# State space stage: normalised rows, the casts of B and C, and the two halves of softplus on ScalarE; step size and its product with h on GpSimd

## Chip, core and metric

The kernel runs on one core of a Trainium2 chip. The metric is the device time of one launch in microseconds; lower is better. All times are in us unless marked ns. Engines are named as in the profile: PE (TensorE), DVE (VectorE), ACT (ScalarE), POOL (GpSimd), SP (the queue that issues the DMAs).

## The reference

The input is x, 16 sequences of 512 steps with 128 features. Four blocks are added to it one after the other; the change lies in the first, a selective state space (Mamba) layer, cut here to what matters:

```python
proj = x @ W_in                              # x: layer-normalised rows
raw, gate = jnp.split(proj, 2, axis=-1)
h = silu(causal_conv(raw, conv_w) + conv_b)  # 256 channels, 4 taps
ts, Bmat, C = jnp.split(h @ W_x, [64, 64 + 16], axis=-1)
dt = softplus(ts @ W_dt + b_dt)
A = -jnp.exp(A_log)
dA  = jnp.exp(dt[..., None] * A)
dBu = dt[..., None] * Bmat[:, :, None, :] * h[..., None]
# state = dA * state + dBu over the steps; y = sum over 16 states of state * C
y = (y + h * D) * silu(gate)
x = x + y @ W_out
```

The other blocks (a feed-forward layer with attention inside, a second recurrence, the feed-forward layer again) are untouched.

## The kernel before

The launch is a row of stages, each with its own buffers: `state_space`, `feed_forward`, `normalised_columns`, `projections`, `recurrence`, `outputs`, `feed_forward`. They follow one another, so a stage that ends earlier lets the rest begin earlier.

Only `state_space` is touched. It treats one sequence (called a batch) at a time, with time along the free axis: 256 channels are two tiles of 128 partitions (`ct` 0 and 1), 512 steps are the columns. Each engine has its own instruction list, written out by hand in the order in which it runs; semaphores tie the lists together. An engine waits in order: what is queued behind a waiting instruction waits too. `pipelined` runs `body(post, mid, pre)` with three batches in flight: `mid` is scanned, `pre` (the next one) is prepared, `post` (the one before) is finished. There are 15 bodies that have both a `mid` and a `pre`; batch 0 is prepared with nothing beside it.

A body has 16 steps n, one for each state. In step n PE spreads row n of B over 128 partitions into PSUM (`rows`, L490) and row n of C (`sums`, L495), ACT makes the decays dA = exp(A dt) (`decays`, L309, for step n+2) and copies the C row to SBUF (`c_rows`, L315). For each k = 2n + ct DVE multiplies `dth` (dt times h) with the B row (`inflow`, L378, two ahead of the scan) and scans (L389). POOL multiplies the scanned state with the C row (L292) and PE adds the products up in PSUM (`add_state`, L483). Rings set how far one engine may run ahead: 8 decays, 2 inflows, 8 states, 16 products, 4 C rows. In between, at fixed steps, the batch `pre` is prepared (`prepare`): rows normalised into `z` (L133), turned by PE (L528), convolution (L518), silu, gate, then three products with W_x and W_dt. B and C come out as one 96-row tile, three copies of their 32 rows; DVE splits it into three bfloat16 parts `bc_hi`, `bc_mid` and a rest that lie below one another in `bc3` (step 11). Softplus is written as

```
softplus(u) = max(u, 0) + ln(1 + exp(-|u|))
```

with u copied by ACT (L336, step 12), |u| by DVE (L449, step 13), Exp and Ln by ACT (L339, L341, step 14), and the sum `dt` and the product `dth` by DVE (L453, L457, step 15). The next body begins on DVE with the statistics of a new batch (`norm_statistics`, then `var`, L416), on POOL with its reciprocal root (`power`, L127), and then the first inflow (L378), which needs `dth`.

## Time and profile before

| what | value |
|---|---|
| time, median of 3 runs | 6304.71 us (6299.03 to 6304.88) |
| the profiled execution: its time, its span | 6296.61 us, 6294.5 us |
| busy over the span | PE 79%, DVE 73%, POOL 62%, ACT 56% |
| first 1324 us (the state space stage): busy | DVE 1202.36, PE 952.02, ACT 702.39, POOL 691.97 |
| granted clock of TensorE, whole span | 0.905 |

The span runs from the first to the last instruction; 2.1 us lie around it. Shares of the whole span mix seven stages; the second last line is the stage that is changed. In it the last result of DVE (L408) ends at 1324 us. A granted clock of 1 is the full one of TensorE's two levels.

### The profile page before, as it was taken

What the parts mean: (1) busy time and instruction counts of PE and PEld (TensorE: products, weight loads), DVE (VectorE), ACT (ScalarE), POOL (GpSimd) and SP (SyncE); (2) the same over time, 40 slices, a digit from 0 to 9 for tenths busy, and PEclk for the clock granted to TensorE, in tenths of its full rate; (3) what the DMA queues carried; (4) which work ended last, traced back from release to release, by engine and by line L of the source; (5) the groups of instructions that cost most, each with busy time, mean ns of one, the idle gap of its engine ahead of it and who ended that gap; (6) DMA issues with size and microseconds to landing.
All of it is one profiled execution on the core that took longest, in us unless ns stands there. A gap on an engine that the chain in (4) does not pass through costs nothing. (4 is left out here: it accounts for less than half of the span.)

```text
span 6294.5 us, 115375 instructions
## 1 busy us (share of the span) xinstructions
PE 4993.4 (79%) x33372; PEld 2672.5 (42%) x33372; DVE 4608.0 (73%) x7307; ACT 3510.4 (56%) x6232; POOL 3930.9 (62%) x3099
## 2 busy tenths in 40 slices
PE   5777777757777499986999999999999966667777
PEld 2333333335555233333444444444444434545554
DVE  7999999969898444445777777777777753368987
ACT  4555555523333266655777777777777754423333
POOL 4555555545554222226999999999999965545554
PEclk8889888988888699998999999999999987778888
DMA  0000000000000222222111111111111123300000
GB/s 14 7 7 7 7 6 7 5 16 10 13 10 10 77 73 86 86 87 77 30 29 37 32 31 29 31 40 30 29 30 39 30 55 84 77 18 13 10 13 7
DMA packets 564253, 205.05 MB, mean 33 GB/s; under 512 B 405880, under 2 KB 533050, under 8 KB 563514
## 3 DMA queue, kind: packets, MB, share of 16 engines
q1 hardware_dynamic: 561410, 194.55, 12.5%
q8 instruction: 228, 3.74, 0.2%
q10 hardware_dynamic: 2304, 4.22, 0.2%
q14 instruction: 311, 2.55, 0.1%
HBM read 110.51 MB, written 92.07 MB: 32 GB/s over the span
## 5 line engine op out<-in xcount | busy, mean ns | idle before, releaser
L1499 POOL TENSOR_TENSOR rc_faded<-rc_state,rc_dc 128x768 f32<-128x768 f32 (+1 forms) x2048 | 2128.3, 1060 | 140.6 <-ACT rc_state L1592 27.8
L1532 DVE TENSOR_TENSOR rc_arg<-rc_faded,rc_ps 128x768 f32<-128x768 f32 (+1 forms) x2048 | 1397.2, 682 | 598.8 <-PE rc_ps L1623 598.8
L1592 ACT ACTIVATE rc_state<-rc_arg 128x768 f32<-128x768 f32 (+1 forms) x2048 | 1177.9, 621 | 554.6 <-DVE rc_arg L1532 554.6
L292 POOL TENSOR_TENSOR ss_prod<-ss_state,ss_c_all 128x512 f32<-128x512 f32 x512 | 659.1, 1298 | 539.3 <-ACT ss_c_all L315 287.0
L1623 PE MATMUL rc_ps<-rc_delta,rc_kt 32*128 32x256 f32 x8192 | 735.3, 428 | 183.3 <-DVE rc_delta L1522 110.2
L680 POOL TENSOR_TENSOR f_pv<-f_s,f_v 128x2048 f32<-128x2048 f32 x128 | 576.1, 4501 | 249.6 <-ACT f_s L719 249.3
L1614 PE MATMUL rc_ps<-rc_state,rc_kq 128*32 128x256 f32 x8208 | 654.7, 391 | 0.5 <-ACT rc_state L1592 0.5
L945 PE MATMUL f_ps<-f_qk,f_ident 128*128 128x256 f32 x2048 | 567.2, 439 | 97.4 <-DVE f_qk L825 94.8
L389 DVE TENSOR_TENSOR_SCAN ss_state<-ss_dA,ss_ps 128x512 f32<-128x512 f32 x512 | 618.9, 1211 | 0.5
L483 PE MATMUL ss_ps<-ss_prod,ss_ident 128*128 128x512 f32 x1024 | 553.4, 671 | 0.0
L1632 PE MATMUL rc_ps<-rc_ident 128*128 128x128 f32 x3072 | 547.9, 301 | 0.0
L945 PEld LDWEIGHTS f_ps<-f_qk,f_ident 128*128 128x128 f32 x2048 | 444.0, 222 | 233.5 <-DVE f_qk L825 156.7
L1632 PEld LDWEIGHTS rc_ps<-rc_ident 128*128 128x128 f32 x3072 | 401.1, 190 | 318.7 <-issue 318.7
L1623 PEld LDWEIGHTS rc_ps<-rc_delta,rc_kt 32*128 32x128 f32 x8192 | 325.3, 183 | 382.5 <-issue 182.3
L1522 DVE TENSOR_TENSOR rc_delta<-rc_ps,rc_own 128x256 f32<-128x256 f32 x1026 | 428.0, 417 | 16.8 <-PE rc_ps L1614 16.8
L378 DVE TENSOR_TENSOR ss_ps<-ss_dth,ss_ps 128x512 f32<-128x512 f32 x512 | 354.8, 696 | 74.0 <-PE ss_ps L490 20.9
L1203 POOL TENSOR_TENSOR pr_rest<-pr_vv,pr_parts 128x512 f32<-128x512 f32 x64 | 82.2, 1285 | 452.0 <-ACT pr_parts L1222 452.0
L315 ACT ACTIVATE ss_c_all<-ss_ps 128x512 f32<-128x512 f32 x256 | 150.9, 589 | 382.5 <-PE ss_ps L495 379.1
L490 PE MATMUL ss_ps<-ss_bc,ss_pick 96*128 96x512 bf16 x256 | 111.2, 434 | 318.9 <-DVE ss_ps L378 318.5
L309 ACT ACTIVATE ss_dA<-ss_dt,ss_a_neg 128x512 f32<-128x512 f32 x512 | 336.0, 711 | 2.9 <-DVE ss_dt L453 2.3
L127 POOL TENSOR_TENSOR f_r<-f_ms,f_minus_half 128x4 f32<-128x4 f32 x64 | 64.8, 1013 | 432.4 <-DVE f_ms L864 386.9
L825 DVE TENSOR_TENSOR f_qk<-f_ps,f_k 128x2048 f32<-128x2048 f32 x128 | 291.9, 2280 | 24.5 <-ACT f_v L773 24.5
(249 smaller groups left out, 8163.1 us busy)
## 6 DMA issues: line engine op xcount, KB each, us to landing
sq_d<-rc_delta SPq DMA_DIRECT2D x2048, 8.0 KB
rc_vc<-v_d SPq DMA_DIRECT2D x408, 64.0 KB, 2.3
v_d<-pr_parts SPq DMA_DIRECT2D x384, 64.0 KB
po_s<-sq_d SPq DMA_DIRECT2D x128, 128.0 KB, 3.3
rc_kc<-k_d SPq DMA_DIRECT2D x35, 256.0 KB, 2.6
rc_qc<-q_d SPq DMA_DIRECT2D x35, 256.0 KB, 2.9
rc_dc<-d_d SPq DMA_DIRECT2D x34, 256.0 KB, 3.3
f_xt<-x SPq DMA_DIRECT2D x32, 256.0 KB, 2.9
```

The lines of the kernel that those rows point to most:

```text
L292: pool.tensor_tensor(prod[:, k % RP, :], state[:, k % RS, :], c_all[:, n % RC, :], ALU.mult).then_inc(prod_ready, 1)
L389: nc.vector.tensor_tensor_scan(state[:, k % RS, :], dA[:, k % RA, :], ps[:, DB + k % RB, :], 0.0, ALU.mult, ALU.add).then_inc(scan_done, 1)
L483: nc.tensor.matmul(ps[:, Y0 + ct, :], ident[:, :], prod[:, k % RP, :], start=(n == 0), stop=(n == ST - 1)).then_inc(y_acc, 1)
L680: pool.tensor_tensor(pv[:, tb % 2, :, :].rearrange("p (h d) g -> p h d g", d=HD), bc(s[:, tb, :, :].unsqueeze(2), P, FH, HD, FH), bc(by_di ...
L945: last = nc.tensor.matmul(ps[:, S0 + tb % 2, 0:256], ident[:, :], qk[:, tb % 2, d, :], start=(d == 0), stop=(d == HD - 1))
L1499: pool.tensor_tensor(faded[:, h, c0:c1].rearrange("p (g v) -> p g v", v=RV), state[:, h, c0:c1].rearrange("p (g v) -> p g v", v=RV), bc(dc ...
L1522: nc.vector.tensor_tensor(delta[:, slot, s % BLK, h, :].rearrange("p (g v) -> p g v", v=RV), ps[:, RB, 0:XW].rearrange("p (g v) -> p g v", ...
L1532: nc.vector.tensor_tensor(arg[:, h, c0:c1].rearrange("p (b w) -> p b w", b=n), faded[:, h, c0:c1].rearrange("p (b w) -> p b w", b=n), ps[: ...
L1592: act.activation(state[:, h, COLS[p][0]:COLS[p][1]], arg[:, h, COLS[p][0]:COLS[p][1]], ACT.Tanh).then_inc(state_ready, 1)
L1614: last = nc.tensor.matmul(ps[32 * x:32 * x + 32, RB, 0:XW], kq[:, s % SR, h * TL + x, :, :, :].rearrange("p a m j -> p (a m j)"), state[:, ...
L1623: last = nc.tensor.matmul(ps[:, UB[h][x], 0:XW], kt[32 * x:32 * x + 32, s // GRP % 2, s % GRP, h, :], delta[32 * x:32 * x + 32, s // BLK % ...
L1632: nc.tensor.matmul(ps[:, bank, XW:XW + P], ident[:, :], ident[:, :], start=True, stop=True, skip_group_check=True)
```

## The change

Seven pieces of the preparation leave DVE. In step 0 the normalised rows are one ACT instruction per 128 rows, `z = x * rstd + shift`, with `shift = -mean * rstd` made by POOL from a new `minus_mean` (DVE, 128x4). In step 11 ACT casts `bc_hi`, copies its first 32 rows to `bc3`, and, after DVE's difference `bc_r1`, casts `bc_mid` and the second 32 rows (from `bc_r1` itself). DVE keeps the two differences, the second now in step 12. In step 12 ACT makes max(u, 0) (Relu) and |u| (Abs) straight from PSUM for each half. Exp and Ln move from step 14 to step 13. `dt` is an addition and `dth` a product on POOL, both 128x1024, placed ahead of POOL's products of step 14. The diff, without the lines that only declare buffers and semaphores:

```diff
@@ gpsimd
                 if pre:
                     pool.wait_ge(var_ready, pre.count())
                     power(pool, rstd[:, :], var[:, :], minus_half[:, :]).then_inc(rstd_ready, 1)
-                for n in range(ST if mid else 0):
-                    for ct in range(CT):
+                    pool.wait_ge(rstd_ready, pre.count())
+                    pool.tensor_tensor(shift[:, :], minus_mean[:, :], rstd[:, :], ALU.mult).then_inc(shift_ready, 1)
+                for n in range(ST):
+                    if pre and n == 14:
+                        pool.wait_ge(ln_ready, pre.count())
+                        pool.tensor_tensor(dt[:, pre.slot, :, :], u[:, :, :], e[:, :, :], ALU.add).then_inc(dt_ready, 1)
+                        pool.wait_ge(dt_ready, pre.count())
+                        pool.wait_ge(h_ready, pre.count(CT))
+                        pool.tensor_tensor(dth[:, pre.slot, :, :], dt[:, pre.slot, :, :], h[:, pre.slot, :, :], ALU.mult).then_inc(dth_ready, 1)
+                    for ct in range(CT if mid else 0):
@@ scalar
-            def prepare(pre, n):
+            def prepare(mid, pre, n):
+                if n == 0:
+                    act.wait_ge(shift_ready, pre.count())
+                    for tb in range(NT):
+                        last = act.activation(z[:, tb, :], xt[:, pre.slot, tb, :], ACT.Identity,
+                                              bias=shift[:, tb:tb + 1], scale=rstd[:, tb:tb + 1])
+                    last.then_inc(z_ready, 1)
...
+                if n == 11:
+                    act.wait_ge(bc_ps, pre.count())
+                    act.activation(bc_hi[:, :], ps[0:96, ODD, :], ACT.Copy).then_inc(hi_ready, 1)
+                    act.wait_ge(hi_ready, pre.count())
+                    act.activation(bc3[0:32, pre.slot, :], bc_hi[0:32, :], ACT.Copy)
+                    act.wait_ge(rest_ready, pre.count())
+                    act.activation(bc_mid[:, :], bc_r1[:, :], ACT.Copy).then_inc(mid_ready, 1)
+                    act.activation(bc3[32:64, pre.slot, :], bc_r1[32:64, :], ACT.Copy).then_inc(upper_ready, 1)
                 if n == 12:
+                    if mid:
+                        act.wait_ge(dt_ready, mid.count())
                     for ct in range(CT):
                         act.wait_ge(dt_ps, pre.count(CT, ct + 1))
-                        act.activation(u[:, ct, :], ps[:, EVEN + ct, :], ACT.Identity, bias=b_dt[:, ct:ct + 1]).then_inc(u_ready, 1)
-                if n == 14:
-                    act.wait_ge(abs_ready, pre.count())
+                        act.activation(u[:, ct, :], ps[:, EVEN + ct, :], ACT.Relu, bias=b_dt[:, ct:ct + 1])
+                        act.activation(e[:, ct, :], ps[:, EVEN + ct, :], ACT.Abs, bias=b_dt[:, ct:ct + 1]).then_inc(u_ready, 1)
+                if n == 13:
+                    act.wait_ge(u_ready, pre.count(CT))
                     act.activation(e[:, :, :], e[:, :, :], ACT.Exp, scale=-1.0).then_inc(dte_ready, 1)
@@ vector
                 norm_statistics(nc, link, xt[:, pre.slot, :, :], stats, mv)
+                nc.vector.tensor_scalar(minus_mean[:, :], mv[:, :, 0], -1.0, None, ALU.mult)
                 nc.vector.tensor_scalar(var[:, :], mv[:, :, 1], LN_EPS, None, ALU.add).then_inc(var_ready, 1)
...
-                    dve.wait_ge(rstd_ready, pre.count())
-                    normalise(nc, xt[:, pre.slot, :, :], z, mv, rstd).then_inc(z_ready, 1)
...
                 if n == 11:
 
-                    dve.wait_ge(bc_ps, pre.count())
-                    link(nc.vector.tensor_copy(bc_hi[:, :], ps[0:96, ODD, :]))
-                    link(nc.vector.tensor_tensor(bc_r1[:, :], ps[0:96, ODD, :], bc_hi[:, :], ALU.subtract))
-                    link(nc.vector.tensor_copy(bc_mid[:, :], bc_r1[:, :]))
-                    nc.vector.tensor_copy(bc3[0:32, pre.slot, :], bc_hi[0:32, :])
-                    nc.vector.tensor_copy(bc3[32:64, pre.slot, :], bc_mid[32:64, :])
+                    dve.wait_ge(hi_ready, pre.count())
+                    nc.vector.tensor_tensor(bc_r1[:, :], ps[0:96, ODD, :], bc_hi[:, :], ALU.subtract).then_inc(rest_ready, 1)
+                if n == 12:
+                    dve.wait_ge(mid_ready, pre.count())
                     nc.vector.tensor_tensor(bc3[64:96, pre.slot, :], bc_r1[64:96, :], bc_mid[64:96, :],
                                             ALU.subtract).then_inc(bc_ready, 1)
-                if n == 13:
-
-                    dve.wait_ge(u_ready, pre.count(CT))
-                    nc.vector.scalar_tensor_tensor(out=e[:, :, :], in0=u[:, :, :], scalar=-1.0, in1=u[:, :, :],
-                                                   op0=ALU.mult, op1=ALU.max).then_inc(abs_ready, 1)
-                if n == 15:
-                    dve.wait_ge(ln_ready, pre.count())
-                    nc.vector.scalar_tensor_tensor(out=dt[:, pre.slot, :, :], in0=u[:, :, :], scalar=0.0, in1=e[:, :, :],
-                                                   op0=ALU.max, op1=ALU.add).then_inc(dt_ready, 1)
...
-                    nc.vector.tensor_tensor(dth[:, pre.slot, :, :], dt[:, pre.slot, :, :], h[:, pre.slot, :, :], ALU.mult).then_inc(dth_ready, 1)
@@ tensor
                 if n == 0:
                     pe.wait_ge(bc_ready, mid.count())
+                    pe.wait_ge(upper_ready, mid.count())
...
                     if ct == 1:
-                        pe.wait_ge(bc_ready, pre.count())
+                        pe.wait_ge(rest_ready, pre.count())
```

On POOL, from the end of its constants to the end of the first body that has a `mid`, the list before reads (the row of 32 is that body's products, two for each step):

```order
L127 TENSOR_TENSOR ss_rstd<-ss_var,ss_minus_half 128x4 x2
L292 TENSOR_TENSOR ss_prod<-ss_state,ss_c_all 128x512 x32
L148 UNCONDITIONAL_BRANCH
L148 ISA
L127 TENSOR_TENSOR ss_rstd<-ss_var,ss_minus_half 128x4
```

and after the change (line numbers are 10 to 28 higher):

```order
L127 TENSOR_TENSOR ss_rstd<-ss_var,ss_minus_half 128x4
L289 TENSOR_TENSOR ss_shift<-ss_minus_mean,ss_rstd 128x4
L302 TENSOR_TENSOR ss_prod<-ss_state,ss_c_all 128x512 x28
L293 TENSOR_TENSOR ss_dt<-ss_u,ss_e 128x1024
L296 TENSOR_TENSOR ss_dth<-ss_dt,ss_h 128x1024
L302 TENSOR_TENSOR ss_prod<-ss_state,ss_c_all 128x512 x4
L148 UNCONDITIONAL_BRANCH
```

The last four products of a body, and the next body's `rstd` and `shift`, now stand behind `dt` and `dth`.

On ACT, steps 12 to 15 of that body before (L309 is a pair of decays, L315 a C row):

```order
L309 ACTIVATE ss_dA<-ss_dt,ss_a_neg 128x512 x2
L315 ACTIVATE ss_c_all<-ss_ps 128x512
L336 ACTIVATE ss_u<-ss_ps,ss_b_dt 128x512 x2
L309 ACTIVATE ss_dA<-ss_dt,ss_a_neg 128x512 x2
L315 ACTIVATE ss_c_all<-ss_ps 128x512 x2
L339 ACTIVATE ss_e<-ss_e 128x1024
L341 ACT_TABLE_LOAD
L341 ACTIVATE ss_e<-ss_e 128x1024
L315 ACTIVATE ss_c_all<-ss_ps 128x512
```

and after, from the added work of step 11 on:

```order
L351 ACTIVATE ss_bc_hi<-ss_ps 96x512
L353 ACTIVATE ss_bc<-ss_bc_hi 32x512
L355 ACTIVATE ss_bc_mid<-ss_bc_r 96x512
L356 ACTIVATE ss_bc<-ss_bc_r 32x512
L319 ACTIVATE ss_dA<-ss_dt,ss_a_neg 128x512 x2
L325 ACTIVATE ss_c_all<-ss_ps 128x512
L362 ACTIVATE ss_u<-ss_ps,ss_b_dt 128x512
L363 ACTIVATE ss_e<-ss_ps,ss_b_dt 128x512
L362 ACTIVATE ss_u<-ss_ps,ss_b_dt 128x512
L363 ACTIVATE ss_e<-ss_ps,ss_b_dt 128x512
L319 ACTIVATE ss_dA<-ss_dt,ss_a_neg 128x512 x2
L325 ACTIVATE ss_c_all<-ss_ps 128x512
```

Behind these stand Exp, the table load, Ln and two C rows. So one C row now follows Exp and Ln instead of preceding them, and there is no table load that was not there before.

On DVE, the seam between that body and the next before:

```order
L389 SCALAR_TENSOR_TENSOR ss_state<-ss_dA,ss_ps 128x512 x2
L453 SCALAR_TENSOR_TENSOR ss_dt<-ss_u,ss_e 128x1024
L457 TENSOR_TENSOR ss_dth<-ss_dt,ss_h 128x1024
L148 UNCONDITIONAL_BRANCH
L148 ISA
L117 BN_STATS ss_stats<-ss_xt 128x6 x4
```

and after:

```order
L416 SCALAR_TENSOR_TENSOR ss_state<-ss_dA,ss_ps 128x512 x2
L148 UNCONDITIONAL_BRANCH
L148 ISA
L117 BN_STATS ss_stats<-ss_xt 128x6 x4
L81 ISA
L119 MEMSET ss_stats 128x6
L121 BN_AGGR ss_mv<-ss_stats 128x2 x4
L81 REGISTER_ALU
L443 TENSOR_SCALAR ss_minus_mean<-ss_mv 128x4
L444 TENSOR_SCALAR ss_var<-ss_mv 128x4
```

The last two scans are followed directly by the statistics (from the second of these bodies on with the finished rows, L408, between them), and one 128x4 instruction is new.

## Rows read from the trace of the kernel before

**Rows 1.** Windows view: one body, length, busy time per engine (instructions), clock, DMA

```profile
607.00:688.00 81.00, 59.52 (x148) 24.81 (x148) 75.35 (x101) 43.88 (x65) 42.23 (x33) 0.88 0.02 7
```

**Rows 2.** Groups of DVE in the stage: busy, mean ns | idle before, releaser

```profile
L389 DVE TENSOR_TENSOR_SCAN ss_state<-ss_dA,ss_ps 128x512 f32<-128x512 f32 x512 | 618.9, 1211 | 0.5
L378 DVE TENSOR_TENSOR ss_ps<-ss_dth,ss_ps 128x512 f32<-128x512 f32 x512 | 354.8, 696 | 74.0 <-PE ss_ps L490 20.9 <-DVE ss_state L389 4.2
...
L457 DVE TENSOR_TENSOR ss_dth<-ss_dt,ss_h 128x1024 f32<-128x1024 f32 x16 | 33.8, 2109 | 0.5
L449 DVE SCALAR_TENSOR_TENSOR ss_e<-ss_u 128x1024 f32<-128x1024 f32 x16 | 27.0, 1687 | 2.0 <-ACT ss_u L336 2.0
L453 DVE SCALAR_TENSOR_TENSOR ss_dt<-ss_u,ss_e 128x1024 f32<-128x1024 f32 x16 | 24.1, 1509 | 3.5 <-ACT ss_e L341 3.5
L133 DVE TENSOR_SCALAR ss_z<-ss_xt,ss_mv,ss_rstd 128x128 f32<-128x128 f32 x64 | 24.1, 435 | 1.3 <-POOL ss_rstd L127 1.3
...
L439 DVE CAST ss_bc_hi<-ss_ps 96x512 bf16<-96x512 f32 x16 | 10.9, 680 | 3.9 <-PE ss_ps L552 3.9
...
L441 DVE CAST ss_bc_mid<-ss_bc_r 96x512 bf16<-96x512 f32 x16 | 6.8, 423 | 0.6
...
L443 DVE COPY ss_bc<-ss_bc_mid 32x512 bf16<-32x512 bf16 x16 | 4.5, 283 | 0.2
```

**Rows 3.** Timeline of DVE, end of one body: start, duration, instruction

```profile
664.03 0.68 DVE L439 CAST ss_bc_hi<-ss_ps 96x512 bf16<-96x512 f32 x1
...
667.23 1.22 DVE L389 TENSOR_TENSOR_SCAN ss_state<-ss_dA,ss_ps 128x512 f32<-128x512 f32 x1
...
680.39 2.33 DVE L389 TENSOR_TENSOR_SCAN ss_state<-ss_dA,ss_ps 128x512 f32<-128x512 f32 x2
682.63 1.54 DVE L453 SCALAR_TENSOR_TENSOR ss_dt<-ss_u,ss_e 128x1024 f32<-128x1024 f32 x1
684.21 2.17 DVE L457 TENSOR_TENSOR ss_dth<-ss_dt,ss_h 128x1024 f32<-128x1024 f32 x1
686.30 0.67 DVE L408 TENSOR_TENSOR ss_xn<-ss_xc,ss_ps 128x512 f32<-128x512 f32 x1
...
688.37 1.29 DVE L378 TENSOR_TENSOR ss_ps<-ss_dth,ss_ps 128x512 f32<-128x512 f32 x2
```

**Rows 4.** Timeline of ACT, the same body

```profile
661.00 0.60 ACT L315 ACTIVATE ss_c_all<-ss_ps 128x512 f32<-128x512 f32 x1 [1.43 <-PE ss_ps L495]
661.50 1.32 ACT L309 ACTIVATE ss_dA<-ss_dt,ss_a_neg 128x512 f32<-128x512 f32 x2
...
665.31 0.68 ACT L336 ACTIVATE ss_u<-ss_ps,ss_b_dt 128x512 f32<-128x512 f32 x1
...
676.67 1.06 ACT L339 ACTIVATE ss_e<-ss_e 128x1024 f32<-128x1024 f32 x1 [0.23 <-DVE ss_e L449]
677.74 1.28 ACT L341 ACT_TABLE_LOAD   x1
```

**Rows 5.** Timeline of PE, the same body: B row of step 15, then of the next body

```profile
675.07 0.52 PE L490 MATMUL ss_ps<-ss_bc,ss_pick 96*128 96x512 bf16 x1
...
682.80 0.38 PE L490 MATMUL ss_ps<-ss_bc,ss_pick 96*128 96x512 bf16 x1
```

**Rows 6.** Groups of POOL, whole span

```profile
L292 POOL TENSOR_TENSOR ss_prod<-ss_state,ss_c_all 128x512 f32<-128x512 f32 x512 | 659.1, 1298 | 539.3 <-ACT ss_c_all L315 287.0 <-DVE ss_state L389 241.0 <-PE ss_ps L483 9.8
L680 POOL TENSOR_TENSOR f_pv<-f_s,f_v 128x2048 f32<-128x2048 f32 x128 | 576.1, 4501 | 249.6 <-ACT f_s L719 249.3
```

**Rows 7.** Line view of L416: ns min/median/max, first and last start

```profile
L416 DVE TENSOR_SCALAR ss_var<-ss_mv x16: 169/169/2491, 15.4 to 1169.4; 128x4 f32<-128x4 f32 x16
```

**Rows 8.** Timeline of POOL, start of the stage

```profile
5.27 12.63 POOL L110 TENSOR_SCALAR_AFFINE_SELECT ss_pick<-ss_pick 96x4096 bf16<-96x4096 bf16 x3
```

**Rows 9.** Timeline of POOL, end of the same body as rows 3

```profile
681.83 3.46 POOL L292 TENSOR_TENSOR ss_prod<-ss_state,ss_c_all 128x512 f32<-128x512 f32 x2 [0.79 <-DVE ss_state L389]
```

More of the change, by code:

```diff
@@ L205, in state_space @@
         rstd, var, minus_half = sb("ss_rstd", [P, NT]), sb("ss_var", [P, NT]), sb("ss_minus_half", [P, NT])
+        minus_mean, shift = sb("ss_minus_mean", [P, NT]), sb("ss_shift", [P, NT])
         zT = sb("ss_zT", [P, PAD + T])
@@ L222, in state_space @@
         xc_ready, z_ready, zT_ps, zT_ready = sem("ss_xc_ready"), sem("ss_z_ready"), sem("ss_zT_ps"), sem("ss_zT_ready")
-        var_ready, rstd_ready = sem("ss_var_ready"), sem("ss_rstd_ready")
+        var_ready, rstd_ready, shift_ready = sem("ss_var_ready"), sem("ss_rstd_ready"), sem("ss_shift_ready")
+        hi_ready, rest_ready, mid_ready, upper_ready = sem("ss_hi_ready"), sem("ss_rest_ready"), sem("ss_mid_ready"), sem("ss_upper_ready")
         h_ps, h_sig, h_ready = sem("ss_h_ps"), sem("ss_h_sig"), sem("ss_h_ready")
@@ L226, in state_space @@
         ts_ps, bc_ps, ts_ready, bc_ready = sem("ss_ts_ps"), sem("ss_bc_ps"), sem("ss_ts_ready"), sem("ss_bc_ready")
-        dt_ps, u_ready, abs_ready, dte_ready, ln_ready = sem("ss_dt_ps"), sem("ss_u_ready"), sem("ss_abs_ready"), sem("ss_dte_ready"), sem("ss_ln_ready")
+        dt_ps, u_ready, dte_ready, ln_ready = sem("ss_dt_ps"), sem("ss_u_ready"), sem("ss_dte_ready"), sem("ss_ln_ready")
         dt_ready, dth_ready = sem("ss_dt_ready"), sem("ss_dth_ready")
@@ L357, in body @@
                     if pre:
-                        prepare(pre, n)
+                        prepare(mid, pre, n)
             pipelined(act, body)
@@ L369, in _ @@
             nc.vector.tensor_scalar(a_neg[:, :, :], a_neg[:, :, :], -1.0, None, ALU.mult).then_inc(taps_ready, 1)
-            pre_link = Chain(dve, pre_step, 5)
+            pre_link = Chain(dve, pre_step, 2)
             def inflow(mid, k):
@@ L415, in statistics, with prepare @@
                 norm_statistics(nc, link, xt[:, pre.slot, :, :], stats, mv)
+                nc.vector.tensor_scalar(minus_mean[:, :], mv[:, :, 0], -1.0, None, ALU.mult)
                 nc.vector.tensor_scalar(var[:, :], mv[:, :, 1], LN_EPS, None, ALU.add).then_inc(var_ready, 1)
-            def prepare(pre, n):
-                link = pre_link
-                if n == 0:
-                    dve.wait_ge(rstd_ready, pre.count())
-                    normalise(nc, xt[:, pre.slot, :, :], z, mv, rstd).then_inc(z_ready, 1)
+                link.end()
+            def prepare(mid, pre, n):
                 if n == 6:
@@ L466, in body @@
                     if pre:
-                        prepare(pre, n)
+                        prepare(mid, pre, n)
                     if post:
```

3 lines of the change are left out of this document (removed).

## The prediction, made before the changed kernel was run

> **What bounds the kernel now.** I read the windows view first, to see which engine fills the stage that is changed; the chain of work that ended last lies in other stages and says nothing here. In a window of one body DVE is busy 75.35 of 81 us, PE 59.52, ACT 43.88, POOL 42.23 [rows 1]. The groups then show that DVE hardly waits: 512 scans of 1211 ns with 0.5 us of idle before them, 512 inflows of 696 ns with 74.0 us, of which 20.9 are put down to PE and 4.2 to a scan; the other 48.9 are a tenth before each [rows 2]. So what leaves DVE shortens the stage, until something DVE needs comes later than DVE asks for it. The three timelines of one body's end [rows 3 to 5] tell where that can happen, and POOL's rows [rows 6 to 9] what it costs to work beside POOL.
>
> **What is removed.** Eight DVE instructions or groups of them go in each batch: z 24.1, |u| 27.0, dt 24.1, dth 33.8, the casts of bc_hi and bc_mid 10.9 and 6.8, two copies of 4.5 (one stands), together 135.7 us over 16 batches or 8.5 per body [rows 2]. Start to start they take about the same: dt 1.58, dth 2.09, the whole split 3.20, of which its two subtractions keep about 1.4 [rows 3]. Less overlap I take 8.4. minus_mean adds a 128x4 instruction like var, 0.17 at most, 0.1 as it overlaps its neighbours [rows 7]. Net 8.3 per body. It is a gain only in the 15 bodies with a mid.
>
> **What is added elsewhere, and whether it stays hidden.** On ACT: two more 128x512 passes from PSUM (0.68 each by u), four of the split (0.60 each by the C row), four 128x128 passes for z (bounded by 0.68 each, nearer half): 5 to 6 us [rows 4] on 43.88 busy, in a body that would be some 73 long. On POOL: dt and dth, each between half of the 2048-column product, 2.25, and twice the 512-column one, 2.6; I take 2.4, so 4.8, plus shift, which lies between the 0 of a pass and the 1.3 of a whole product [rows 6]. 42.23 becomes about 48. Neither engine is full; what counts is lateness at the seam. I follow it on the clock of rows 3 to 5, leaving everything before the split where it is (z moves all engines alike).
>
> DVE starts bc_r1 when the bc_hi cast starts now, 664.03, since ACT has bc_hi by about 662.2: its C row starts at 661.00 and the cast follows it, 0.6 each; the decays now at 661.50 come after the split [rows 4]. With 0.72 for each subtraction and 1.92 for a scan with its inflow (1211 + 696 ns, rounded up for the gap [rows 2]): two scans to 668.6, the rest of the split to 669.3, four more scans to 677.0, the last two without inflow in 2.24 (680.39 to 682.63) to 679.25, and 2.07 from the finished rows to the next inflow (686.30 to 688.37 [rows 3]) to 681.3, with minus_mean 681.4. Now it is 688.37: 7 earlier, z's 1.5 having gone in the body's first steps.
>
> ACT can go on with bc_mid when bc_r1 ends, 664.75. Two passes of 0.6, a decay pair 1.32, a C row, four passes of 0.68, a pair, a C row, then Exp 1.06, the table load 1.28, Ln 1.06 [rows 4]: 664.75 + 1.2 + 1.32 + 0.6 + 2.7 + 1.32 + 0.6 + 3.4 = 675.9. POOL then makes dt and dth in 4.8, ready at 680.7 (681.1 with 2.6 each). DVE asks at 681.4. **Hidden, with 0.3 to 0.7 to spare**; if the cover goes, each us late costs 1 us per body, 15 in all. The decays behind dt have the time of dth.
>
> PE: the B row of step 15 starts at 675.07 and the B row of the next body ends at 683.18, 8.1 later, with PE working through in between [rows 5]. The former needs inflow 29, done at 673.2 on the new clock; so the first B row is there at 681.3, against 681.4: level, nothing to spare.
>
> **Waits that the change adds on DVE.** Behind dth POOL has four products in arrears, back to back from 680.7 to 685.8, and minus_mean and var fall there. var took 169 ns in its median run, with POOL waiting for it, but 2491 ns at 15.4 [rows 7], while POOL's masks ran until 17.90 [rows 8]: it ended with POOL. dth shows the same in the body's end: 2.17, while POOL's two products took 3.46 instead of 2.6 [rows 3, 6, 9]. So an instruction of DVE with two SBUF inputs, or a small one like var, waits for the POOL instruction under way. The Trainium skill, SBUF — State Buffer, section Who interferes with whom, states it so: one port pair is shared, held for a whole instruction, and the one that comes second is blocked; the trace agrees, 2491 ns for 169. Without lock minus_mean and var cost 0.3; with it, minus_mean waits for the rest of a product, between 0 and 1.3, on average 0.6, and var either follows at once or lets the next product go first, 0 or 1.3; I take 1.2 for both, bounds 0 and 2.6. The last subtraction of the split (two SBUF inputs, at 668.6) meets the products of step 12, which start when the late C row is there, about 667.8: 0 to 1.3, I take 0.5. The gating product yT has the same bounds; POOL has caught up by then, I take 0.2. The moved dt, dth and |u| no longer wait so themselves; that is in their 8.4. The waits at the seam also cover what PE or dth are late, so these are not added.
>
> Per body 8.3 - 1.2 - 0.5 - 0.2 = 6.4, times 15 = 96. **Batch 0** has no cover: dt and dth take 4.8 instead of 3.6 (2109 + 1509 ns [rows 2]), and z waits for shift: 1 to 2 dearer. Sum: 95 us less. The profiled execution, 6296.61, becomes 6202; the median of the runs shown is 8 us higher, so **I predict 6210 us** for the median.
>
> GPSIMD Engine Reference of the Trainium skill, section 4.1 Engine selection, advises against elementwise two-input work on GpSimd, about half as fast as on VectorE. By that alone the stage loses: 4.8 - 3.6 = 1.2 per batch, 19 us, 6324. The rows differ from it only in that POOL is idle half of the body; the rule decides if its time lies on the path (the rival of the other side below).
>
> **The rivals.**
> - Clean: POOL's and DVE's instructions do not meet, or the lock passes quickly. For it: yT and the last subtraction show no wait now. Against: POOL must be in arrears behind dth. 15 x 8.3 - 1 = 123 less, 6181. Chance 0.20.
> - Full waits: all four (minus_mean, var, the subtraction, yT) wait for a whole product of 1.3: 8.3 - 5.2 = 3.1 per body, 45 less, 6259. For it: 2491 ns. Against: four times the worst phase. Chance 0.10.
> - PE next: DVE already waits 20.9 us for B rows [rows 2], and PE has nothing to spare at the seam. If those waits double, the forecast loses 21: 6231. For it: PE's work is packed closer. Against: at the clock of this body, 0.88 in the mean [rows 1], 59.5 still fit into 74. Chance 0.17. If they vanish instead, 6189 or, with the clean case, 6160: chance 0.04 for the latter.
> - The other side: dt and dth lie on the path. DVE would stand at the first inflow; the gain of 8.3 is gone when dth comes at 689.7 instead of 680.7, that is when the two POOL instructions take 13.8 together, 6.9 each against 2.25 to 2.6 [rows 6], or when Ln ends 9 us later than 675.9. Every us beyond costs 15. With 7.5 each it would be 6304.7 + 18 = 6323. Chance 0.04.
> - The forecast: 0.45, own range 6190 to 6230.
>
> **How the numbers follow.** These add to 1. 6175 to 6250 holds forecast, clean and PE next and leaves out full waits, the other side and 6160, together 0.18; it also spans the lock bounds between 6181 and 6250. About 0.2%, 12.6 us, is what a measurement of this kernel can tell from no change. All cases but the other side are faster by more: faster 0.95; a part of that case, and mixtures, ends within it: 0.02; slower 0.03.
>
> **What would show it.** In the trace after, the DVE idle at the first inflow of a body, put down to POOL's dth or PE's B row, should be under 1 us; minus_mean and var should read well over 169 ns in most bodies, the last subtraction over 0.68; dt and dth 2.2 to 2.6 on POOL; the bodies about 74 us apart instead of about 80. Wrong would be: dth much longer, Ln later than two steps before the seam, or a wait of ACT for shift that delays the C rows of the next body.

## The result, and the profile after

The changed kernel takes 6204.68 us in the median of 4 runs (6200.69 to 6213.02), the kernel before 6304.41 beside it; the ratio is 0.9845, with a 95% interval of 0.9828 to 0.9863. The profiled execution took 6205.51 us, its span is 6203.8. The rows below are those that answer to the rows of before.

Windows view, two bodies (columns as in [rows 1]):

```profile
565.89:638.56 72.67, 57.85 (x148) 24.41 (x148) 67.78 (x87) 48.37 (x75) 45.98 (x37) 0.93 0.03 7
638.56:711.62 73.06, 55.83 (x148) 23.80 (x148) 67.14 (x85) 48.37 (x75) 45.42 (x37) 0.95 0.03 8
```

A body is 73 us instead of 80, DVE is busy 67 to 68 us in it instead of 75, ACT 48 instead of 44, POOL 46 instead of 42. Both engines that took work still have room. PE's same 148 instructions take 57.85 and 55.83 us instead of 59.52, at a granted clock of 0.93 and 0.95 instead of 0.88.

The same view for the 14 bodies from the first inflow of the stage to the 15th body's, before and after:

```profile
53.39:1169.57 1116.18, 823.77 (x2044) 343.99 (x2044) 1043.85 (x1327) 614.96 (x910) 591.49 (x462) 0.89 0.02 7
56.28:1077.96 1021.68, 786.12 (x2044) 333.42 (x2044) 944.91 (x1187) 677.30 (x1050) 645.78 (x503) 0.94 0.03 7
```

Groups of DVE over the whole stage, as in [rows 2]:

```profile
L416 DVE TENSOR_TENSOR_SCAN ss_state<-ss_dA,ss_ps 128x512 f32<-128x512 f32 x512 | 619.8, 1213 | 0.5
L405 DVE TENSOR_TENSOR ss_ps<-ss_dth,ss_ps 128x512 f32<-128x512 f32 x512 | 354.9, 696 | 85.8 <-PE ss_ps L500 26.8 <-POOL ss_dth L296 10.4
...
L430 DVE TENSOR_TENSOR ss_yT<-ss_y,ss_gate 128x1024 f32<-128x1024 f32 x16 | 20.2, 1265 | 0.5
L466 DVE TENSOR_TENSOR ss_bc<-ss_bc_r,ss_bc_mid 32x512 bf16<-32x512 f32 x16 | 18.2, 1139 | 1.2 <-ACT ss_bc_mid L355 0.7
...
L117 DVE BATCH_NORM_STATS2 ss_stats<-ss_xt 128x6 f32<-128x128 f32 x64 | 13.9, 279 | 9.0 <-issue 9.0
...
L443 DVE TENSOR_SCALAR ss_minus_mean<-ss_mv 128x4 f32<-128x4 f32 x16 | 11.2, 702 | 0.5
...
L444 DVE TENSOR_SCALAR ss_var<-ss_mv 128x4 f32<-128x4 f32 x16 | 3.6, 227 | 0.0
```

Scans and inflows cost what they did. What is new lies in the idle time before the inflows, L405 (26.8 put down to PE, 20.9 before, of which the first inflows of the bodies 7.6 now and nothing before; one wait of 10.4 for dth, in batch 0), in the 9.0 us "issue" ahead of the statistics (2.0 before), and in three durations: minus_mean 702 ns for an instruction that the prediction put at 170 at most without a wait, var 227, the last subtraction (L466) 1139 where it was 683.

Timeline of DVE at two successive ends of a body, as [rows 3]; the second one lies at the edge of the loop over pairs of bodies:

```profile
619.09 0.68 DVE L463 TENSOR_TENSOR ss_bc_r<-ss_ps,ss_bc_hi 96x512 f32<-96x512 f32 x1
...
623.65 1.16 DVE L466 TENSOR_TENSOR ss_bc<-ss_bc_r,ss_bc_mid 32x512 bf16<-32x512 f32 x1
...
632.54 2.33 DVE L416 TENSOR_TENSOR_SCAN ss_state<-ss_dA,ss_ps 128x512 f32<-128x512 f32 x2
...
636.70 0.98 DVE L443 TENSOR_SCALAR ss_minus_mean<-ss_mv 128x4 f32<-128x4 f32 x1
637.59 0.16 DVE L444 TENSOR_SCALAR ss_var<-ss_mv 128x4 f32<-128x4 f32 x1
638.56 1.29 DVE L405 TENSOR_TENSOR ss_ps<-ss_dth,ss_ps 128x512 f32<-128x512 f32 x2 [0.81 <-PE ss_ps L500]
...
710.00 0.87 DVE L117 BATCH_NORM_STATS2 ss_stats<-ss_xt 128x6 f32<-128x128 f32 x4 [0.66 <-issue]
...
711.32 0.23 DVE L443 TENSOR_SCALAR ss_minus_mean<-ss_mv 128x4 f32<-128x4 f32 x1
...
711.62 1.29 DVE L405 TENSOR_TENSOR ss_ps<-ss_dth,ss_ps 128x512 f32<-128x512 f32 x2
```

The first seam has a wait for GpSimd (minus_mean, 0.98) and then one for PE's first B row (0.81). The second has next to nothing of either (minus_mean meets the last 0.2 us of a product, 0.23); there DVE stands 0.66 us for "issue" ahead of its statistics.

Timelines of ACT and of POOL at the first of them, as [rows 4] and [rows 9]:

```profile
622.83 0.67 ACT L362 ACTIVATE ss_u<-ss_ps,ss_b_dt 128x512 f32<-128x512 f32 x1
623.40 0.68 ACT L363 ACTIVATE ss_e<-ss_ps,ss_b_dt 128x512 f32<-128x512 f32 x1
...
626.81 1.08 ACT L366 ACTIVATE ss_e<-ss_e 128x1024 f32<-128x1024 f32 x1
...
629.20 1.06 ACT L368 ACTIVATE ss_e<-ss_e 128x1024 f32<-128x1024 f32 x1
```

```profile
630.33 2.34 POOL L293 TENSOR_TENSOR ss_dt<-ss_u,ss_e 128x1024 f32<-128x1024 f32 x1 [0.83 <-ACT ss_e L368]
632.84 2.36 POOL L296 TENSOR_TENSOR ss_dth<-ss_dt,ss_h 128x1024 f32<-128x1024 f32 x1 [0.17 <-POOL ss_dt L293]
635.15 4.95 POOL L302 TENSOR_TENSOR ss_prod<-ss_state,ss_c_all 128x512 f32<-128x512 f32 x4
```

dth is ready at 635.20, and DVE is done with var at 637.75: 2.5 us to spare. minus_mean begins at 636.70, inside POOL's four products in arrears. It is so at every seam of two bodies that has statistics, as the line view of L443 shows (ns min/median/max):

```profile
L443 DVE TENSOR_SCALAR ss_minus_mean<-ss_mv x16: 170/977/1153, 19.4 to 1076.1; 128x4 f32<-128x4 f32 x16
```

The first two of the 16 meet no product and take 170 and 171 ns. At each of the other 14 seams minus_mean (13 times, 225 to 1153 ns) or var (once, 1278 ns) is the long one, and it ends 0.03 us after a product of POOL ends.

Timeline of PE at the same two seams, as [rows 5] (L500 is a B row, L492 the sums of states, four matmuls for each state, L522 the output):

```profile
628.85 0.39 PE L500 MATMUL ss_ps<-ss_bc,ss_pick 96*128 96x512 bf16 x1 [2.84 <-DVE ss_ps L405]
...
629.41 3.45 PE L492 MATMUL ss_ps<-ss_prod,ss_ident 128*128 128x512 f32 x4
...
638.14 0.38 PE L500 MATMUL ss_ps<-ss_bc,ss_pick 96*128 96x512 bf16 x1
...
702.74 0.39 PE L500 MATMUL ss_ps<-ss_bc,ss_pick 96*128 96x512 bf16 x1 [2.85 <-DVE ss_ps L405]
...
703.18 1.88 PE L492 MATMUL ss_ps<-ss_prod,ss_ident 128*128 128x512 f32 x4
704.90 1.95 PE L522 MATMUL ss_ps<-ss_w_out,ss_yT 128*128 128x128 f32 x16
...
710.34 0.38 PE L500 MATMUL ss_ps<-ss_bc,ss_pick 96*128 96x512 bf16 x1
```

In the first seam the four matmuls of one state take 3.45 us, in the second 1.88; a windows view gives a granted clock of 0.53 for the one and 1.00 for the other. So the first B row of the next body ends at 638.52 in the one, and DVE has waited for it; in the other it ends at 710.72, before DVE wants it at 711.62.

**Where the time comes from.** The medians lie 99.7 us apart, the two profiled executions 91.1 (the one of before was 8 below its median). The stage's last finished rows start at 1226.19 instead of 1323.44, 97.2 earlier. The first inflow of the stage is 2.9 later (56.28 for 53.39); the 14 bodies from there to the 15th first inflow take 1021.68 instead of 1116.18, that is 6.75 less each; the 15th body, 72.70 for 78.05, gives 5.4, the last 0.3. In the profiled execution 7.3 were given back in code that is not touched: by the timelines of ACT the last feed-forward stage begins with its 128x128 passes for hn at 5542.88 before and at 5444.87 after, and from there to the span's end it is 751.6 us before and 758.9 after. In the profiles of this study that stage, and the like one behind the state space stage, take 746 to 754 us from there to ACT's last pass (here 746.3 and 753.6), in whatever kernel. Several us of a difference between two kernels can come from there; where it matters I therefore also give the start of the stage's last finished rows, called the stage's end below.

### The profile page after: what moved, and what is told of

Same layout as the page of the kernel before. It is cut to its first block and busy times, and to the rows that moved or that the text cites. A ratio compares the mean times of both kernels' runs of the same rounds, so it can differ in the third digit from the quotient of the medians.

```text
span 6203.8 us, 115383 instructions
## 1 busy us (share of the span) xinstructions
PE 4962.9 (80%) x33372; PEld 2668.6 (43%) x33372; DVE 4498.0 (73%) x7147; ACT 3580.9 (58%) x6392; POOL 3993.3 (64%) x3147
## 5 line engine op out<-in xcount | busy, mean ns | idle before, releaser
L302 POOL TENSOR_TENSOR ss_prod<-ss_state,ss_c_all 128x512 f32<-128x512 f32 x512 | 646.4, 1281 | 409.3 <-ACT ss_c_all L325 331.0
L416 DVE TENSOR_TENSOR_SCAN ss_state<-ss_dA,ss_ps 128x512 f32<-128x512 f32 x512 | 619.8, 1213 | 0.5
L492 PE MATMUL ss_ps<-ss_prod,ss_ident 128*128 128x512 f32 x1024 | 516.9, 632 | 0.0
L405 DVE TENSOR_TENSOR ss_ps<-ss_dth,ss_ps 128x512 f32<-128x512 f32 x512 | 354.9, 696 | 85.8 <-PE ss_ps L500 26.8
L500 PE MATMUL ss_ps<-ss_bc,ss_pick 96*128 96x512 bf16 x256 | 102.3, 400 | 276.6 <-DVE ss_ps L405 276.3
L835 DVE TENSOR_TENSOR f_qk<-f_ps,f_k 128x2048 f32<-128x2048 f32 x128 | 292.1, 2282 | 24.8 <-ACT f_v L783 24.8
```

What stands on the lines that cost most here:

```text
L302: pool.tensor_tensor(prod[:, k % RP, :], state[:, k % RS, :], c_all[:, n % RC, :], ALU.mult).then_inc(prod_ready, 1)
L416: nc.vector.tensor_tensor_scan(state[:, k % RS, :], dA[:, k % RA, :], ps[:, DB + k % RB, :], 0.0, ALU.mult, ALU.add).then_inc(scan_done, 1)
L492: nc.tensor.matmul(ps[:, Y0 + ct, :], ident[:, :], prod[:, k % RP, :], start=(n == 0), stop=(n == ST - 1)).then_inc(y_acc, 1)
```

## The experiments

All ran 4 to 11 times beside the kernel before (6298 to 6299 us in the median of its 9 to 21 runs); on that footing the changed kernel is 6201 (0.9845 of 6298.5), while the expectations below reckon from 6304 and 6204. The diffs are shortened.

**The three parts alone.** Each is the kernel before with one part of the change, as in the diff: z with shift and minus_mean; the split; or Relu, Abs, and dt and dth on GpSimd.

> The kernel before with one part of the change alone: the normalised rows z by ACT from rstd and a shift that GpSimd makes, minus_mean on DVE. Theory (the stage is as long as DVE's work plus what DVE is made to wait): z's 1.5 us leave each of 15 bodies, minus_mean's 0.1 comes, dt and dth stay on DVE so that GpSimd has no arrears at the seam and minus_mean and var wait for nothing: about 21 us less than before, 6283 against 6304. Rival (the early B rows of the body bound DVE anyway, 0.9 to 2.1 us at step 6): the waits for them grow by what z gives, and the kernel gains under 8 us, 6296 or more.

6293.48 us, 0.9989 (0.9980 to 0.9998); stage's end 1318.76, 4.7 earlier. The theory's 21 did not come, but not for the rival's reason: the inflows wait 23.9 us for PE in the 13 bodies between 100 and 1150 us, where it is 19.8 in the kernel before, 4 more, and the first inflow is 2.4 later. The rest, 10 us, is another wait, as the timeline of DVE at a loop's edge shows:

```profile
446.36 0.87 DVE L117 BATCH_NORM_STATS2 ss_stats<-ss_xt 128x6 f32<-128x128 f32 x4 [0.33 <-issue]
448.64 0.06 DVE L119 MEMSET ss_stats<- 128x6 f32 x1 [1.41 <-issue]
```

Such stands come to 12.2 us in the stage, in the kernel before to 2.0. From the last scans to the first inflow it takes 10.20 us at the loop's edges and 7.98 at the other seams, in the kernel before 8.53 and 7.98.

> The kernel before with the split of B and C alone changed: bc_hi, bc_mid and the two copies by ACT, the two subtractions on DVE. Theory: 10.9 + 6.8 + 4.5 us in 16 batches leave DVE, 1.4 per body, and 0.46 come back, because the last subtraction now meets GpSimd's products of step 12 (1139 ns in the changed kernel instead of 682): 15 x 0.9 = 14 us less than before, 6290. Rival (no lock, the 1139 ns has to do with the other parts): the subtraction stays at 0.68 and 21 us go, 6283.

6292.26 us, 0.9987 (0.9978 to 0.9996); stage's end 6.7 earlier. The wait of the last subtraction is there without the other parts, in the group of DVE:

```profile
L451 DVE TENSOR_TENSOR ss_bc<-ss_bc_r,ss_bc_mid 32x512 bf16<-32x512 f32 x16 | 18.2, 1139 | 1.2 <-ACT ss_bc_mid L340 0.7
```

That is the lock's 0.46, so the rival falls. The other 7 us were lost mostly at the loop's edge again (10.04 us there, 7.98 at the other seams; 10.3 us of stands for issue instead of 2.0), and in part to PE.

> The kernel before with the step size alone changed: Relu and Abs by ACT, Exp and Ln a step earlier, dt and dth by GpSimd; z and the split stay on DVE. Theory: |u| 1.69, dt 1.51 and dth 2.11 leave DVE, 5.3 per body; GpSimd is in arrears at the seam, and var, now without minus_mean ahead of it, waits 0 to 1.3, 0.7 in the mean; PE's B row may add 0.4: 15 x 4.2 = 63 less, batch 0 is 2 to 3 dearer: 60 less than before, 6244. The three parts then give 21 + 14 + 60 = 95 of the 100 that the whole gives. Rival (the chain Ln, dt, dth bounds the seam when the split is still on DVE and the seam comes early): DVE stands at the first inflow for GpSimd's dth by 1 us or more, 6260 and above.

6244.31 us, 0.9916 (0.9903 to 0.9930); stage's end 48.6 earlier. Groups of DVE:

```profile
L425 DVE TENSOR_SCALAR ss_var<-ss_mv 128x4 f32<-128x4 f32 x16 | 9.3, 582 | 0.5
...
L121 DVE BATCH_NORM_AGGREGATE ss_mv<-ss_stats 128x2 f32<-128x6 f32 x64 | 6.6, 158 | 9.2 <-issue 8.4
```

var waits (582 ns, 0.4 us more than alone, where 0.7 was expected), and DVE waits for dth in batch 0 only, so the rival falls. The time is the one expected only because the kernel before is 6 us lower in these runs; the gain is 54, and 49 in the stage, instead of 60. 8.4 us of issue lie inside the statistics and 5.8 ahead of them; the loop's edges take 7.24, the other seams 5.16. Together the parts shorten the stage by 60, the whole change by 97: in each part alone the loop's six edges eat some 12 to 13 (six times 2.06 to 2.22), in the kernel before 3 and in the whole change 5. That is some 27 of the 37 us. Only for z was it tried without the edges.

**The loop's edge itself.** The z part, with DVE's program of this stage written out:

```diff
-            pipelined(dve, body)
+            straight(body)      # for c in range(1, B - 1): body(c - 1, c, c + 1)
```

> The kernel before with z alone on ACT (as in the run of that part, 6293.5 instead of the 6283 expected), and DVE's program of the state space stage written out for all 16 batches instead of a loop over pairs of bodies. Theory (z's 1.5 us do leave each body, but DVE then stands at the loop's edge, once in two bodies, for the issue of its next instructions: 1.4 to 1.7 us among the statistics and 0.3 to 0.6 before them, the seam there takes 10.20 us instead of 7.98): without the edge 7 x 2.2 = 15 us less than with it, 6278. Rival (the issue time belongs to the length of DVE's program, not to the edge, or PE's B rows hold the body in any case): the stands stay or turn up elsewhere, 6290 or more.

6277.51 us, 0.9968 (0.9956 to 0.9979); stage's end 1304.30, 14.5 earlier than with the loop. All seams take 7.96 now, and no "issue" of more than 0.25 us is left in the stage. The theory holds: the loop's edge had cost the z part 14 us. Against the kernel before the stage is 19 shorter; some 3 of these are that kernel's own edge (8.53 for 7.98), and z's own part of 21 is short by 2 for PE (21.8 us between 100 and 1150 instead of 19.8), 2.4 in batch 0 and 1.2 in the last body. The Trainium skill, Runtime: NRT & Kernel Launch, section Instruction fetch mechanics, has a rule for it: a taken branch to a page of the program that isn't in the engine's window makes the engine fetch that page before it goes on. The runs agree in the place of the stand and in that it goes with the branch; that it is a fetch no trace here shows.

**dt and dth back on DVE**, in the changed kernel:

```diff
-                    if pre and n == 14:            # POOL: dt, dth
+                if n == 15:                        # DVE: the same two instructions
```

> The changed kernel with dt and dth back on DVE behind step 15 (dt now as a sum of ACT's two halves), all else as changed. Theory: 3.6 us per body come back to DVE, 54; the lock waits of minus_mean and var (0.85 per body, since GpSimd is no longer in arrears) and the wait for the first B row (0.4 in the mean) go, -19; batch 0 gets 3 cheaper: about 32 us more than the changed kernel, 6236. Rival (GpSimd's dt and dth are on the path, since they take 4.7 where DVE took 3.6): the kernel is as fast as the changed one or faster, 6204 or less.

6239.78 us, 0.9907 (0.9892 to 0.9922), 35 to 39 slower than the changed kernel; stage's end 34.9 later. Groups of DVE:

```profile
L460 DVE TENSOR_TENSOR ss_bc<-ss_bc_r,ss_bc_mid 32x512 bf16<-32x512 f32 x16 | 18.2, 1141 | 1.2 <-ACT ss_bc_mid L349 0.7
...
L437 DVE TENSOR_SCALAR ss_minus_mean<-ss_mv 128x4 f32<-128x4 f32 x16 | 2.7, 170 | 0.5
L438 DVE TENSOR_SCALAR ss_var<-ss_mv 128x4 f32<-128x4 f32 x16 | 2.6, 164 | 0.0
```

With GpSimd out of arrears minus_mean and var are back at 170 and 164 ns, while the last subtraction, which meets other products, stays at 1141. The rival falls: GpSimd needs longer for dt and dth (2.34 + 2.36 us, DVE 1320 + 2112 ns in the mean), and yet the kernel is faster with them there. DVE's dth has a wait for GpSimd in its 2.1, as the line view shows:

```profile
L467 DVE TENSOR_TENSOR ss_dth<-ss_dt,ss_h x16: 1224/2171/2174, 52.7 to 1181.4; 128x1024 f32<-128x1024 f32 x16
```

The 1224 is that of batch 0, which meets no product; the sum dt takes 1226 there. In the bodies dth meets products of GpSimd and waits 0.9 us. So the move takes a lock wait off DVE too. The prediction weighed a rule of the Trainium skill against it (GPSIMD Engine Reference, section 4.1 Engine selection): its factor of about two agrees, 1.9 against DVE's instructions that meet nothing, and it doesn't decide, as the time lies off the path.

**How much room dth has.** One or three more products of the same shape on GpSimd between dt and dth:

```diff
+                        for late in range(1):      # or 3
+                            pool.tensor_tensor(spare[:, late, :, :], dt[:, pre.slot, :, :], h[:, pre.slot, :, :], ALU.mult)
```

> The changed kernel with one more 128x1024 product on GpSimd between dt and dth, into a tile that nobody reads: dth is 2.36 us later, the four products behind it too. Theory (dth has 2.5 us to spare at the seam, as the trace of the changed kernel shows: ready at 635.20, wanted at 637.75): next to nothing in the bodies, 2.4 in batch 0; 0 to 8 us more than the changed kernel, 6204 to 6212. Rival (the spare of my forecast, 0.3 to 0.7, is right, the rest being a wait that DVE would have anyway): 1.7 to 2.1 per body, 25 to 31 us more, 6230 to 6236.

6208.61 us, 0.9858 (0.9842 to 0.9873), 8 more than the changed kernel's 6201; stage's end 8.9 later, of which 2.6 in batch 0 and 5.5 in the next 14 bodies, 0.4 each. Timelines of POOL and of DVE at a seam:

```profile
641.37 2.36 POOL L299 TENSOR_TENSOR ss_dth<-ss_dt,ss_h 128x1024 f32<-128x1024 f32 x1
```

```profile
643.67 0.16 DVE L447 TENSOR_SCALAR ss_var<-ss_mv 128x4 f32<-128x4 f32 x1
644.75 1.29 DVE L408 TENSOR_TENSOR ss_ps<-ss_dth,ss_ps 128x512 f32<-128x512 f32 x2 [0.92 <-PE ss_ps L503]
```

dth ends at 643.73, var at 643.83, and DVE still waits for PE. The room is 2.5 us, and the rival falls.

> The changed kernel with three more 128x1024 products on GpSimd between dt and dth, into tiles that nobody reads: dth is 7.1 us later. Theory (2.5 us to spare): DVE stands at the first inflow for 4.6 us, of which the waits for the lock and for the first B row, 0.85 and 0.4 in the mean, were there already; 3.4 to 4.6 per body and 7 in batch 0: 58 to 76 us more than the changed kernel, 6262 to 6280. Rival (spare 0.3 to 0.7): 6.4 to 6.8 per body, 103 to 109 more, 6307 to 6313.

6269.48 us, 0.9953 (0.9939 to 0.9966); stage's end 67.9 later than in the changed kernel. DVE's first inflows:

```profile
678.02 1.29 DVE L408 TENSOR_TENSOR ss_ps<-ss_dth,ss_ps 128x512 f32<-128x512 f32 x2 [4.69 <-POOL ss_dth L299]
...
754.60 1.29 DVE L408 TENSOR_TENSOR ss_ps<-ss_dth,ss_ps 128x512 f32<-128x512 f32 x2 [2.43 <-POOL ss_dth L299]
```

Now dth bounds each seam. A body is 77.1 us in the mean of 14, 4.1 more than in the changed kernel, as 7.1 of delay with 2.5 of room should give (4.6, less what was waited there already).

**The seam without the lock.** minus_mean and var by GpSimd:

```diff
-                nc.vector.tensor_scalar(minus_mean[:, :], mv[:, :, 0], -1.0, None, ALU.mult)
-                nc.vector.tensor_scalar(var[:, :], mv[:, :, 1], LN_EPS, None, ALU.add).then_inc(var_ready, 1)
+                    pool.tensor_tensor(minus_mean[:, :], mv[:, :, 0], minus_one[:, :], ALU.mult)
+                    pool.tensor_tensor(var[:, :], mv[:, :, 1], eps[:, :], ALU.add).then_inc(eps_ready, 1)
```

> The changed kernel with minus_mean and var made by GpSimd from the aggregated statistics (with constant tiles of -1 and of the epsilon), so that DVE has nothing at the seam that waits for GpSimd. Theory (the lock costs where PE's first B row isn't later): in one body of two DVE gains about 1.1, in the other the wait for the B row of 0.8 grows by as much: 8 us less than the changed kernel, 6196. Rival 1 (the lock waits are hidden behind PE in all bodies): no change, 6204. Rival 2 (the lock is the whole cost of the seam, PE follows DVE): 0.85 to 1.0 per body, 13 to 15 us less, 6190.

6198.33 us, 0.9844 (0.9831 to 0.9858), the ratio of the changed kernel; stage's end 0.6 earlier. The theory fell, and rival 1 has its number: no change. The timeline of DVE at two seams:

```profile
636.99 1.29 DVE L412 TENSOR_TENSOR ss_ps<-ss_dth,ss_ps 128x512 f32<-128x512 f32 x2 [1.88 <-PE ss_ps L511]
...
708.95 0.88 DVE L450 BATCH_NORM_STATS2 ss_stats<-ss_xt 128x6 f32<-128x128 f32 x4 [2.34 <-issue]
```

At one, as at every second seam, the wait for PE is 1.88 instead of 0.81. At the other, a loop's edge, DVE stands 2.34 for issue; in the whole stage issue takes 13.4 us instead of 9.0 and the inflows' wait for PE 35.6 instead of 26.8. These 13 us are about what the two instructions and their waits had taken (11.2 and 3.6). So taking the lock away alone gave nothing: with PE in this order, PE is then late at every seam, with its B row or, at the edges, with what the next run shows.

**PE's order at the seam.** The sums of the states 10 and 11 one step earlier:

```diff
-                for summed in range(n - LAG, n - LAG + 1) if n < ST - 1 else range(ST - 1 - LAG, ST - LEFT):
+                for summed in range(n - LAG, n - LAG + 1) if n < 13 else (9, 10) if n == 13 else range(n - LEFT, n - LEFT + 1):
```

> The changed kernel with PE's sums of the states 10 and 11 a step earlier (two sums at step 13, one at 14 and 15), so that PE, which now stands for 2.8 us before the B row of step 15, has one sum less between that row and the first B row of the next body. Theory (PE's order at the seam costs DVE 0.8 in one body of two and 3.2 in the last, and the sum of 3.45 us at the lower clock follows PE's idle time): that wait goes, 7 x 0.8 + 2.6, about 8 us less than the changed kernel, 6196. Rival (the lock sets the seam, PE only follows): under 2 us, 6203.

6188.18 us, 0.9824 (0.9811 to 0.9837); stage's end 12.0 earlier. No first inflow waits for a B row any more (7.6 us in the changed kernel); the rival falls. The other 4.4 are DVE's stands for issue, 4.6 us instead of 9.0, though DVE's program is the same. What they go with, the traces show. Output of PE (L522) and statistics of DVE (L117) at a slow edge of the changed kernel:

```profile
996.29 2.67 PE L522 MATMUL ss_ps<-ss_w_out,ss_yT 128*128 128x128 f32 x16
```

```profile
1001.97 0.87 DVE L117 BATCH_NORM_STATS2 ss_stats<-ss_xt 128x6 f32<-128x128 f32 x4 [2.19 <-issue]
```

The statistics begin 3.0 us after the output ends, 3.15 at the edge shown above (706.85 and 710.00). DVE's last instruction of a body, the finished rows (L435), waits for this output. At all six edges, here and with the sums early, these are 3.0 to 3.4 us, whether the output ended 0.2 us before the last scan or 1.9; DVE's scans cover the rest. So a late output shows as a long stand (2.2 to 2.5 at the three edges with the slow sums), an early one as a short one (0.7 to 0.9).

The slow sums are gone with the idle time ahead of them. PE's B row of step 15, sums early:

```profile
623.75 0.39 PE L500 MATMUL ss_ps<-ss_bc,ss_pick 96*128 96x512 bf16 x1 [1.13 <-DVE ss_ps L405]
```

The idle time is 1.1 to 1.2 us instead of 2.8 to 2.9, and the four matmuls behind it run at granted clock 1.00 at all 15 seams. In the changed kernel they run at 1.00 at five and at 0.53 to 0.67 at ten: at seven of the ten the first inflow waits for its B row, the other three are the edges with the long stand, and at none of the five is there a wait.

**The last subtraction by GpSimd**, between its products of steps 12 and 13:

```diff
+                    if pre and n == 13:
+                        if mid:
+                            pool.wait_ge(prod_ready, mid.count(NK, 13 * CT))
+                        pool.wait_ge(mid_ready, pre.count())
+                        pool.tensor_tensor(bc3[64:96, pre.slot, :], bc_r1[64:96, :], bc_mid[64:96, :],
+                                           ALU.subtract).then_inc(bc_ready, 1)
+                        pool.wait_ge(bc_ready, pre.count())
```

> The changed kernel with the last subtraction of the split on GpSimd, between its products of steps 12 and 13, behind a wait for those of step 12. Theory (DVE is the bound and the subtraction takes it 1.17 us, 0.46 of it a wait for GpSimd's products): 1.1 to 1.2 us per body leave DVE, GpSimd has idle time of 1.07 and 0.83 us there: 15 x 1.15 = 17 us less than the changed kernel, 6187. Rival (GpSimd is the bound at this place: dt and dth come 1.3 to 1.6 later, PE's seam stays): under 5 us, 6199 or more.

6183.42 us, 0.9809 (0.9796 to 0.9822); stage's end 24.8 earlier, 8 more than expected, since in this packing the inflows also wait less for PE (13.8 us in 14 bodies instead of 23.7). DVE waits for dth only in batch 0 and, 1.47 us, in the last body, which has no statistics.

**All three, with the loop and without.**

> The changed kernel with the three changes of its seams together: minus_mean and var on GpSimd, the last subtraction on GpSimd, PE's sums of the states 10 and 11 a step earlier. Theory (the lock waits and PE's first B row cover each other, so that one alone gave 2 to 7 us and 12 us, both together give their sum and more): 12 for PE, 0.85 x 15 = 13 for the seam without the lock, 17 for the subtraction: 42 less than the changed kernel, 6160. Rival (one limit is behind both: dth of GpSimd, which gets 1.3 to 1.6 us of subtraction and 0.5 of small work ahead of it where DVE asks 3 us earlier): DVE stands at the first inflow for dth, 0.5 to 2 per body, 6175 to 6190.

6165.87 us, 0.9793 (0.9780 to 0.9807): faster than both kernels. Stage's end 29.3 earlier than in the changed kernel, not 42, but the rival's dth is not what holds it (DVE waits 0.62 us for it at the first seam and 1.12 at the last, at no other). The seams fell to 4.79 us at the loop's edges and 4.18 at the others, from 6.55 and 5.74. Most of what is missing, DVE waits in the middle, for the B row of step 6: within 14 bodies the inflows but the first wait 28.4 us for PE instead of 18.4. Timelines of DVE and of PE in one body (L542 is the convolution):

```profile
648.85 0.70 DVE L419 TENSOR_TENSOR ss_ps<-ss_dth,ss_ps 128x512 f32<-128x512 f32 x1 [2.31 <-PE ss_ps L514]
```

```profile
641.63 0.61 PE L514 MATMUL ss_ps<-ss_bc,ss_pick 96*128 96x512 bf16 x1 [4.01 <-DVE ss_ps L419]
...
642.46 3.62 PE L506 MATMUL ss_ps<-ss_prod,ss_ident 128*128 128x512 f32 x4
645.87 2.73 PE L542 MATMUL ss_ps<-ss_zT,ss_w_tap 128*128 128x512 f32 x4
648.43 0.38 PE L514 MATMUL ss_ps<-ss_bc,ss_pick 96*128 96x512 bf16 x1
```

The changed kernel has 2.05 there and 1.08 in the next body, this one 2.3 to 2.5 in 12 of 14 bodies. PE's four matmuls of a sum before it take 3.62 us, at a granted clock of 0.50, after 4.01 us of idle, and the convolution stands between them and the B row.

> The three changes together, and DVE's program of the stage written out instead of its loop. Theory (the loop's edge costs DVE its stand for issue, 0.7 to 2.5 us once in two bodies in the changed kernel, 0.7 to 0.9 with PE's sums earlier): 5 to 10 us less than with the loop. Rival (the edge is covered by the wait for the first B row or for dth): no difference, within 3 us.

6179.66 us, 0.9811 (0.9798 to 0.9824). The theory fell: the edge is gone, all seams but the first two take 4.00 to 4.03 us, and the stage ends 2.4 later than with the loop, as the wait in the middle is 2.1 to 2.5 in every body. The profiled executions lie 19.1 us apart; of the rest 10.7 lie in the two feed-forward stages, 752.3 and 752.0 by the timelines of ACT, with the loop 746.8 and 746.8, and 5 in the stages between them. Why these differ wasn't settled.

## Why the prediction was right

**The bound.** DVE's work set the length of a body: 80 became 73, the prediction said about 74. dt and dth on GpSimd lie off the path, shown by the run with one more product (6 us in the bodies instead of the rival's 25 to 31) and by the one with both back on DVE (35 slower).

**The sum of 6.4 per body, measured 6.75, holds by two errors of opposite sign.** In the 14 bodies DVE's busy time fell from 1043.85 to 944.91, 7.07 per body. Lock waits count as busy, 1.22 per body, so the 8.3 removed stand. Of the locks, the last subtraction was sized right (0.5 forecast, 1170 - 683 ns or 0.49 measured), yT was less (0.2, 0.05; one of 16 meets a product), minus_mean and var were too dear: 1.2 forecast, 0.68 measured (777 - 170 and 237 - 169 ns in these bodies). The mechanism is shown, and the clean case falls with it: the waits are there when GpSimd is in arrears and end with its products, and they are gone when it isn't (170 and 164 ns with dt and dth on DVE). The Trainium skill's rule of the shared port pair (SBUF — State Buffer, Who interferes with whom), on which they were put, agrees with these numbers.

What the sum lacked is idle time of DVE, 72.3 us in the 14 bodies before and 76.8 after, 0.32 per body: its stands for issue at the loop's edge, 9.0 instead of 2.0, and the waits for PE, 22.8 instead of 19.8; against them the inflows' waits for a scan went, 3.3, and 2.3 of shorter gaps. By terms 8.3 - 0.68 - 0.49 - 0.05 - 0.32 = 6.76. The step that failed is "The waits at the seam also cover what PE or dth are late, so these are not added": for dth it holds, but the first inflows wait 7.6 us for PE behind the lock, and the stands come on top. Both come from PE's slow sums at the seam, as the run with the sums early shows: without them the stage is 12.0 shorter, about the 7.6 and 4.4 of the two. So "PE next" was no rival to the forecast but a part of it, with 26.8 us of waits instead of the doubled 41.8.

**The timeline.** "Hidden, with 0.3 to 0.7 to spare" was too little: 2.5. The 1.7 of lock waits that the prediction took for the subtraction and the seam are not in that clock; with them it would have been 2.0 to 2.4. dt and dth took 2.34 and 2.36 (2.4 forecast). Ln ended 10.5 after bc_r1 instead of 11.15, since ACT's four passes from PSUM follow each other at 0.57 and not 0.68; and DVE asks 18.7 after the start of bc_r1 instead of 17.4, held by the subtraction and by minus_mean. For PE the 8.1 from the B row of step 15 to the next body's became 9.7 at the seam with the slow clock, and 8.0 at the other (702.74 to 710.72); it is 9.6 to 9.7 at nine of the 15 seams.

**Batch 0** cost 2.9 instead of 1 to 2. The stage as a whole gave 97.2 where 95 were forecast. The profiled execution came to 6205.51 instead of 6202, because of the 7.3 in the untouched stage; the median, put 8 above the profiled execution, was 0.8 below it. That these two errors cancel in part is luck.

**What stays open**: why the untouched stages vary, the feed-forward ones from 746 to 754 us, and why the sums at a seam run at the full clock at five seams of the changed kernel and lower at ten. That the stand at the loop's edge is a fetch is the skill's reading; the runs only show that it goes with the loop.
